# VectorE's order in the attention stack: copying the transposed probabilities before, not after, the row maximum

**Profiler page.** How to read it: one execution, slowest core, us unless ns; L and a number is a source line. 1 busy time by engine, 2 the same in 40 slices (tenths; PEclk the granted TensorE clock), 3 DMA queues, 4 the chain that set the end, 5 groups by cost and what they waited for, 6 DMA issues and landing times.

```text
span 2971.0 us, 70309 instructions
## 1 busy us (share of the span) xinstructions
PE 2541.5 (86%) x27016; PEld 2035.7 (69%) x27016; DVE 1942.4 (65%) x3364; ACT 1704.8 (57%) x4821; POOL 1176.8 (40%) x732
## 2 busy tenths in 40 slices
PE   4788888888859998999989998999878888888885
PEld 3666767676747776777767776777656676767774
DVE  5777666666556665666656665666576776766663
ACT  3666666767535554555545554555456667666663
POOL 5877676666530000000010000000187776767671
PEclk8999999999979999999999999999989999999998
DMA  4111111111010000000000000000011111111111
GB/s 117 31 26 30 30 28 28 29 29 32 19 41 9 7 4 6 12 8 7 1 13 8 7 4 13 9 7 4 1 23 28 30 26 33 26 30 30 30 29 36
DMA packets 81798, 65.28 MB, mean 22 GB/s; under 512 B 38983, under 2 KB 64371, under 8 KB 81523
## 3 DMA queue, kind: packets, MB, share of 16 engines
q1 hardware_dynamic: 81523, 61.57, 8.5%
HBM read 10.17 MB, written 2.10 MB: 4 GB/s over the span
## 4 chain that ended last, share of the span: by engine, by line
PE 53%; DVE 22%; issue 12%; ACT 10%; DMA 1%; SPq 1%; POOL 0%; DVEq 0%; POOLq 0%; ACTq 0%
PE ps_z L897 8%; PE ps_qk L864 7%; PE ps_v L883 4%; DVE t L646 4%; PE ps_z L339 4%; PE ps_qk L245 3%; PE ps_t L356 3%; DVE t L637 3%; PE ps_w L922 3%; PE ps_w L913 2%; ACT sq L468 2%; DVE probs_t L674 2%; PE ps_w L927 2%; DVE ca_nmax L1218 2%; ACT probs L490 2%
## 5 line engine op out<-in xcount | busy, mean ns | idle before, releaser
L772 POOL TENSOR_TENSOR rn<-ss,minus_half 128x16 f32<-128x16 f32 x128 | 373.5, 2918 | 234.9 <-DVE ss L658 230.2
L490 ACT ACTIVATE probs<-ps_s,nmax 128x128 f32<-128x128 f32 x1024 | 359.9, 382 | 40.5 <-DVE nmax L669 36.7
L1057 ACT COPY ca_pt<-ps_t 128x128 f32<-128x128 f32 (+3 forms) x384 | 163.2, 425 | 331.9 <-PE ps_t L883 331.7
L766 POOL TENSOR_TENSOR t<-t 128x1024 f32<-128x1024 f32 x128 | 302.6, 2364 | 72.6 <-DVE t L646 72.4
L897 PE MATMUL ps_z<-ca_pt,va 128*64 128x128 f32 x4608 | 307.2, 278 | 0.9 <-DVE ca_z L1196 0.9
L864 PE MATMUL ps_qk<-qm 64*128 64x512 f32 (+2 forms) x1152 | 277.9, 367 | 5.9 <-ACT ca_p L1081 5.9
L864 PE MATMUL ps_s<-qm 64*128 64x512 f32 (+2 forms) x1152 | 277.8, 366 | 0.0
L897 PEld LDWEIGHTS ps_z<-ca_pt,va 128*64 128x64 f32 x4608 | 246.3, 136 | 44.0 <-issue 37.5
L637 DVE TENSOR_TENSOR t<-ps_qk,cos_t 128x1024 f32<-128x1024 f32 x128 | 156.8, 1225 | 181.1 <-ACT sq L468 148.4
L1307 POOL TENSOR_SCALAR xn<-x,ca_mv,ca_rstd 128x128 f32<-128x128 f32 x32 | 24.9, 793 | 621.3 <-PE ps_qk L938 621.2
L484 ACT COPY probs_t<-ps_w 128x512 f32<-128x512 f32 x128 | 75.1, 587 | 319.3 <-PE ps_w L326 319.3
(11 more groups left out here) (194 smaller groups left out, 7015.8 us busy)
## 6 DMA issues: line engine op xcount, KB each, us to landing
v_mix<-v_cur SPq DMA_DIRECT2D x248, 128.0 KB, 2.3
m_cur<-m_sb SPq DMA_DIRECT2D x32, 256.0 KB, 2.5
h<-y SPq DMA_DIRECT2D x32, 128.0 KB
h<-y SPq DMA_DIRECT2D x32, 127.0 KB
result<-x SPq DMA_DIRECT2D x4, 512.0 KB, 4.2
x<-in_x_in SPq DMA_DIRECT2D x4, 448.0 KB, 7.1
cos_t<-in_rot_cos SPq DMA_DIRECT2D x2, 512.0 KB, 6.1
sin_t<-in_rot_sin SPq DMA_DIRECT2D x2, 512.0 KB, 6.3
```

The source lines that it names most:

```text
L490: e = sc.activation(probs[:, h, :], ps_s[:, P * h:P * h + P], ACT.Exp, bias=nmax[:, v % 2, h:h + 1], accum_out=rsum[:, v % 2, h:h + 1])
L766: g.tensor_tensor(t1[:, s % 2, :, :, :], t1[:, s % 2, :, :, :], t2[:, :, :, :], ALU.add)\
L772: g.tensor_tensor(rn[:, :], ss[:, :], minus_half[:, :], ALU.pow).then_inc(S["powered"], 1)
```

**Timings so far.**

| | before |
|---|---|
| median of 3 runs | 2969.27 us (2964.89 to 2979.58) |
| profiled execution: its time, its span | 2972.93 us, 2971.0 us |
| busy: PE, DVE, ACT, POOL | 2541.5, 1942.4, 1704.8, 1176.8 us |
| share of the chain that ended last: PE, DVE, issue, ACT | 53%, 22%, 12%, 10% |
| row maximum L669, mean of one | 1216 ns (300 to 900 us) |
| DVE copy of the probabilities L674, mean of one | 681 ns (300 to 900 us) |
| PE idle before the `values` products L339 | 119.0 us, 117.5 of it ended by the DVE copy L674 |

**Computes.**

```python
def local_attention(q, k, v):            # window 64, looks at its own and the previous window
    ...
    sim = jnp.einsum('bhwid,bhwjd->bhwij', bq, bk)
    ...
    sim = jnp.where(mask, -jnp.finfo(sim.dtype).max, sim)
    attn = jax.nn.softmax(sim, axis=-1)
    out = jnp.einsum('bhwij,bhwjd->bhwid', attn, bv)
    return out.reshape(b, h, n, d)

def _layer(x, ...):
    qkv = shift_token(x) @ wqkv
    ...                                  # l2norm, scales, rotary on q and k
    x = x + local_attention(q, k, v) @ wo
    h = layernorm(shift_token(x)) * lg + lb
    a, g = split(h @ w1 + b1)
    return x + (a * gelu(g)) @ w2 + b2

x = x + 0.5 * stack(layernorm(x))
x = x + causal_attention(layernorm(x))
x = x + 0.5 * stack(layernorm(x))
```

**Modification.** VectorE's `probs_out(s - 3)` (L674) is called ahead of `row_max(s - 2)` (L669) instead of behind it. Both functions and all their waits stay as they are.

```diff
                 if unit(s):
                     rotate_sin()
+                if unit(s - 3):
+                    probs_out(s - 3)
                 if unit(s - 2):
                     row_max(s - 2)
                 if unit(s - 3):
-                    probs_out(s - 3)
                     norm_z(s - 3)
                 if unit(s):
                     sum_squares()
```

**After the run.** New time over old: 1.011, so slower.

| | before | after |
|---|---|---|
| median | 2973.58 us (2964.89 to 2979.58, 4 runs) | 3009.34 us (3005.54 to 3011.0, 4 runs) |
| profiled execution: time, span | 2972.93, 2971.0 us | 3011.0, 3008.2 us |
| mean granted clock of TensorE | 0.969 | 0.958 |
| both stack passes, first to last rotation (L637) | 1486.9 us | 1521.6 us |

The changed kernel takes 1.011 times the time of the one before (95% interval 1.0079 to 1.014), 35.8 us more by the medians. In the profiled executions the two stack passes carry 34.7 us of it. The time between them, the causal stage, is the same (1378.3 us before, 1377.8 us after).

What follows compares the result with a forecast made beforehand. Each stack slot was taken as a race between TensorE's and ScalarE's branches: losses 0.54 + 0.96 + 0.67 = 2.17 us, net 1.04 us per four slots, 33 us over two passes, cut to 27 us: 2996 us, range 2974 to 3014 us.

Steps and rivals of the forecast that it cites:

- 27 us were predicted: Both stack passes: net loss over two passes of 16 tiles, 33 us, put at 27 us for the passes' ends.
- The race of two branches, slot by slot: Stack slots: copy, values, transposes, projection on TensorE against row maximum, exponentials, copies on ScalarE; first shortened, second lengthened.
- k = 0: 1.13 us predicted: Slot k = 0, VectorE late after hidden statistics: taking the row maximum out of the chain gains 1.13 us.
- k = 1: 0.54 us predicted: Slot k = 1: exponentials come 0.96 us later, ScalarE absorbs 0.42 us, so the slot loses 0.54 us.
- ScalarE's 0.42 us of idle time: Slot k = 1: what ScalarE can absorb of the later exponentials before it holds up others, 0.42 us.
- k = 2: 0.96 us predicted: Slot k = 2: copy waits 0.35 us for transposes, holds VectorE 0.61 us; the chain through the exponentials loses 0.96 us.
- k = 3: 0.67 us predicted: Slot k = 3: exponentials come 0.96 us later, ScalarE absorbs 0.29 us, so the slot loses 0.67 us.
- The wait of the copy read in k = 2: Copy put first in k = 2 waits 0.35 us for TensorE's four transposes; counted within the 0.96 us.
- The number of tiles: Two stack passes of 16 tiles make 33 us; less at the ends of the passes, 27 us.
- The other side: Stack: waits swallow ScalarE's lateness, only k = 0's 32 x 1.13 = 36 us gain stays, 2933 us; faster by over 0.5%: 0.1.

**Why the prediction came out right, and for half of the reason.**

The changed kernel is slower, by 35.8 us (3009.34 us against 2973.58); 27 us were predicted. The causes are two. The copy ahead of the row maximum delays ScalarE's exponentials in three of four slots by more than it gains in the fourth: 0.89 us for a tile of 47.43 us at the full clock, some 13 to 20 us over both passes. And the later exponentials lengthen one wait of TensorE, behind which its clock falls to the lower level: 14 to 21 us more. The prediction had the first and not the second.

A slot is measured here from one start of VectorE's rotation with the cosines to the next, as a median over tiles 6 to 14 of both stack passes; a tile is four slots, k = 0 to 3.

- **The race of two branches, slot by slot, held.** The prediction said that the change shortens the branch copy, values products, transposes, and lengthens the branch row maximum, exponentials, and that VectorE's arrival decides which counts. With the copy ahead in k = 0 alone the kernel took 2933.60 us, with it in the three other slots alone 3054.02 us, against 2975.05 us for the kernel before.
- **k = 0: 1.13 us predicted, 1.14 us measured** (12.73 to 11.59 us). In these slots the gain was larger than that on the whole, because TensorE's wait for the copy there had been one of those behind which the clock fell: the six low-clock slots k = 0 of about 14.35 us are gone as well. The predicted gain was read from such a tile, in which the narrow products took 4.50 us; at the full clock they take 2.87 us. The 1.14 us are measured between slots at the full clock.
- **k = 1: 0.54 us predicted, 0.93 us measured** (9.71 to 10.64 us, also with the copy ahead in this slot alone). The step that failed: ScalarE's 0.42 us of idle time ahead of the square was taken as room for the late exponentials. The square itself did end only 0.42 us later in its slot (9.65 us after the slot's start before, 10.07 us after, in the tiles looked at). But the hidden tile's copy and its split (`hn_lo`) also come behind the exponentials, TensorE's next transposes wait for the split, and VectorE's rotation, which ends the slot, now waits for these transposes and no longer for the square; that path had no such room. TensorE's wait for the split went from none to 10.8 us in eight tiles.
- **k = 2: 0.96 us predicted, 0.63 us measured in the changed kernel, 0.9 us with the copy ahead in this slot alone** (about 12.17 us against 11.25, at the full clock). The term was right for the state it was read from. With k = 1 changed too, VectorE starts the slot behind TensorE's transposes, and the copy's wait for them is gone.
- **k = 3: 0.67 us predicted, 0.47 us measured** (13.74 to 14.21 us at the full clock). The wait of the copy read in k = 2 was carried over to k = 3, where there is hardly any: VectorE's start is set there by TensorE.
- **The number of tiles.** The prediction counted 32 tiles with a discount for the ends. In the eight tiles 2 to 5 of both passes, in which VectorE also takes statistics of the input, k = 2 did not lose but gained 0.6 us (12.48 to 11.88 us): there VectorE had been held up by one small instruction (2.27 us in the tile looked at) and had set the end of the slot; in the changed kernel the instruction is shorter (1.68 us), and the late exponentials fitted in. So these tiles gain 0.3 us each where the 18 later ones lose 0.89 us, together about 13 us, and the order alone is worth less than the 27 us that were written down for it.
- **The clock was missing from the sum.** TensorE's wait for the next tile's input grew from 1.4 to 2.9 us a tile (from 2.7 to 2.9 us in tiles 2 to 5), and behind it the granted clock fell to 0.50 in many tiles: k = 3 was longer than 14.6 us, mostly 15.8 to 16.2, in 12 of the 18 tiles 6 to 14 of both passes, and not 14.2. With a value projection that TensorE repeats three times in this wait, the clock stayed at 1.00 in the tile looked at, every slot k = 3 of tiles 2 to 14 was at 14.2 us, and the passes were 29.5 us shorter; the kernel before gained 8.2 us in its passes from two repeats in its wait in k = 0. With the repeats in both, the passes differ by 13.4 us instead of 34.7. Some low-clock slots were left in the kernel before with its repeats (four slots k = 3 of about 15.0 us, some of k = 2, about 7 us in all), which is why the order's share is given as 13 to 20 us. In tiles 6 to 14 the clock loss comes from k = 2: with the copy ahead there alone TensorE was at 0.50 for 65 us of them, with it ahead in k = 1 or in k = 3 alone for 3 us, in the kernel before for 10 us; and of the 33 us that the order in k = 2 alone cost, 22 us went when the wait was filled. In tiles 2 to 5 the copy ahead in k = 3 alone was enough: five of eight slots k = 3 were at 15.3 to 15.8 us.
- **The other side did not come.** The prediction's strongest way to a faster kernel, 2933 us, was that only the gain in k = 0 stays. That is the time of the kernel with the change in k = 0 alone (2933.60 us); in the changed kernel the other slots' losses were real.

Thus the sign and the mechanism were right, and the nearness of 2996 to 3009 us is partly luck: the order was priced too high, and the clock not at all.

The Trainium skill ("TensorE: Matmul & The Clock Gate", section "HAM oscillation — how this bites in real kernels") tells of a matmul kernel in which TensorE's clock falls again and again at waits that repeat with the loop. These runs agree in kind: the clock of the changed kernel is 0.50 behind a wait of 2.89 us in the tile looked at, and 1.00 there once the wait is filled with matmuls.

**What to carry to other kernels.**

Where a software pipeline has slots of different make-up, price a reordering for each kind of slot, by which of its two consumers is the late one there, and make it only where it pays: the same two calls swapped in one slot of four gave -41.5 us, and in the other three +79.0 us. An idle time of an engine is room only for the path that ends in it; look for every other consumer of the work that comes later. And when a wait of TensorE grows, read the granted clock behind it: filling the wait with a harmless repeat of a matmul shows in one run what the clock costs, and can be worth keeping (2911.95 us with the copy ahead in k = 0 and some of k = 2, and repeats in the long waits alone). A repeat that lasts longer than the wait costs time itself: 11.66 us instead of 11.23 in k = 2.

**What the runs showed of the hardware.**

The clock does not fall behind every long wait. In the changed kernel a wait of 2.91 us in one tile (at 493.51 us) was followed by the clock at 1.00, and one of 2.89 us in the tile before it by 0.50; in the kernel before, waits of 1.74 us in k = 0 were followed by 0.50 in some tiles only. What decides between them is not settled by these runs. Filling the waits removed nearly all of the falls in the slots concerned.

In the tiles with input statistics a VectorE instruction on 128x16 elements (L658), which takes 174 ns in most slots, took 2.27 us in k = 2 of the kernel before:

```profile
293.02 2.27 DVE L658 TENSOR_SCALAR ss<-ss 128x16 f32<-128x16 f32 x1
295.21 0.67 DVE L625 TENSOR_TENSOR h_lo<-ps_w,h_hi 64x512 fp32r<-64x512 f32 x1
```

GpSimd was adding two tiles in SBUF at that time:

```profile
292.90 2.37 POOL L766 TENSOR_TENSOR t<-t 128x1024 f32<-128x1024 f32 x1
```

The small instruction began 0.12 us after GpSimd's and ended just behind it (295.29 and 295.27 us); `h_lo`, for which TensorE waits, follows. This fits the 12.48 us of k = 2 in these tiles. The other kernels move the two against each other. In the same slot, the addition and the small instruction in the changed kernel, with the copy ahead in k = 1 alone, and in k = 2 alone (the addition's line number moves with the edits):

```profile
288.51 2.38 POOL L767 TENSOR_TENSOR t<-t 128x1024 f32<-128x1024 f32 x1
289.25 1.68 DVE L658 TENSOR_SCALAR ss<-ss 128x16 f32<-128x16 f32 x1
```

```profile
287.79 2.39 POOL L770 TENSOR_TENSOR t<-t 128x1024 f32<-128x1024 f32 x1
289.33 0.88 DVE L658 TENSOR_SCALAR ss<-ss 128x16 f32<-128x16 f32 x1
```

```profile
289.00 3.12 POOL L611 TENSOR_SCALAR y<-x,ln_mv,ln_rs 128x128 f32<-128x128 f32 x4
291.67 0.17 DVE L658 TENSOR_SCALAR ss<-ss 128x16 f32<-128x16 f32 x1
292.09 2.35 POOL L770 TENSOR_TENSOR t<-t 128x1024 f32<-128x1024 f32 x1
```

The later it begins in the addition, the shorter it is, and ahead of the addition it takes 0.17 us. In the kernel before, 42 of its 128 executions began during an addition, those of k = 0 among them (0.75 us; 1.90 us in the changed kernel), and all 42 ended 0.03 to 0.04 us behind it. That fits the slots k = 2 of these tiles, which fell to 11.19 us with the copy ahead in k = 1 alone, where the instruction is 1.4 us shorter.

The Trainium skill ("SBUF — State Buffer", section "Who interferes with whom") says that VectorE's tensor_scalar can need a pair of SBUF ports that it shares with GpSimd, that the pair is locked for a whole instruction, and that whoever comes second is blocked until it ends; the rows of the addition agree. The last rows show where that does not carry over: the small instruction took 0.17 us while GpSimd was in its own tensor_scalar (L611, four in 3.12 us), so by these rows (GpSimd's times in the profile are rough) it did not wait for that one.
